# Four reorderings in a four-layer cross-attention kernel: a query chunk, a norm's transposes, MLP weight splits and a load

**Trace summary.** One profiled execution on the slowest core, in us unless ns is written; L12 is line 12 of the kernel. 1 busy time (PEld: TensorE's weight loads), 2 busy tenths in 40 slices (PEclk: granted clock), 3 DMA queues, 4 the chain that ended last, 5 costly groups with the idle time before them and its releaser, 6 DMA issues. The chain is left out here.

```text
span 547.1 us, 11115 instructions; the slowest of 8 cores (536.9 to 547.1 us)
## 1 busy us (share of the span) xinstructions
PE 501.8 (92%) x3853; PEld 395.9 (72%) x3853; DVE 381.6 (70%) x1033; ACT 319.2 (58%) x713; POOL 224.2 (41%) x308
## 2 busy tenths in 40 slices
PE   6899999999998699999997999999998898899886
PEld 6678899898887599998987786344446553667665
DVE  3499998899986788987785567678525881455325
ACT  3366766566754676666675444467754577254833
POOL 3067656655650676665487025142111023200530
PEclk8699999999999999999998998599999999989979
DMA  7941014121121011112200246201000010004000
GB/s 172 330 158 60 4 55 135 59 98 44 35 71 47 2 58 59 59 41 69 96 1 2 81 140 185 54 10 42 16 1 0 7 73 4 0 1 155 2 12 11
DMA packets 15755, 33.48 MB, mean 61 GB/s; under 512 B 2610, under 2 KB 7571, under 8 KB 15316
## 3 DMA queue, kind: packets, MB, share of 16 engines
q1 hardware_dynamic: 15268, 31.98, 18.8%
q10 hardware_dynamic: 432, 0.79, 0.6%
HBM read 29.76 MB, written 0.13 MB: 55 GB/s over the span
## 5 line engine op out<-in xcount | busy, mean ns | idle before, releaser
L456 POOL TENSOR_TENSOR probs<-probs,denom 128x512 f32<-128x512 f32 x64 | 66.7, 1042 | 56.8 <-DVE denom L862 56.5
L449 POOL TENSOR_TENSOR w_lo<-lent,w_hi 128x512 fp32r<-128x512 f32 x32 | 41.5, 1295 | 26.3 <-DVE w_hi L386 15.2
L851 DVE CUSTOM_DVE_ANT_0 junk<-bank,zeros,lk_logit 128x512 bf16<-128x512 f32 x64 | 47.6, 744 | 5.3 <-PE bank L35 3.6
L1617 DVE CUSTOM_DVE_ANT_0 l1masked<-bank,l1mask 128x512 f32<-128x512 f32 x64 | 41.5, 689 | 13.0 <-PE bank L1438 8.4
L728 ACT ACTIVATE probs<-bank,neg_max 128x512 f32<-128x512 f32 x64 | 44.0, 688 | 9.0 <-DVE neg_max L851 9.0
L868 DVE TENSOR_TENSOR pt_lo<-bank,pt_hi 128x512 fp32r<-128x512 f32 x64 | 43.6, 681 | 5.0 <-ACT pt_hi L739 4.9
L610 PE MATMUL bank<-ident,probs 128*128 128x128 f32 x256 | 39.5, 277 | 7.4 <-POOL probs L456 7.2
L1559 ACT ACTIVATE l1pt<-bank 128x512 f32<-128x512 f32 x64 | 34.7, 595 | 19.6 <-PE bank L1469 19.1
L739 ACT ACTIVATE pt_hi<-bank 128x512 fp32r<-128x512 f32 x64 | 38.1, 595 | 12.5 <-PE bank L610 12.5
L610 PEld LDWEIGHTS bank<-ident,probs 128*128 128x128 f32 x256 | 29.8, 141 | 15.7 <-POOL probs L456 11.8
L704 ACT ACTIVATE k_hi<-bank,cols 128x512 fp32r<-128x512 f32 x32 | 22.0, 688 | 31.2 <-PE bank L35 31.1
(11 more groups left out here) (417 smaller groups left out, 1592.1 us busy)
## 6 DMA issues: line engine op xcount, KB each, us to landing
lent<-in_kv_dram SPq DMA_DIRECT2D x15, 512.0 KB, 3.4
fcraw<-in_wq_dram SPq DMA_DIRECT2D x9, 256.0 KB, 4.4
wo_raw<-in_wo_dram SPq DMA_DIRECT2D x1, 2048.0 KB
wo_raw<-in_wo_dram SPq DMA_DIRECT2D x8, 256.0 KB, 3.7
fcraw<-in_fc_dram SPq DMA_DIRECT2D x2, 1024.0 KB, 7.7
fcraw<-in_l_w_dram SPq DMA_DIRECT2D x2, 1024.0 KB, 5.1
fcraw<-in_mlp_dram SPq DMA_DIRECT2D x2, 1024.0 KB, 6.3
fcraw<-in_wq_dram SPq DMA_DIRECT2D x1, 1536.0 KB, 19.2
```

The source lines that it names most:

```text
L449: pool.tensor_tensor(w_lo[:, p % 2, at:at + 2], raw, w_hi[:, p % 2, at:at + 2].bitcast(FP32), ALU.subtract).then_inc(w_split, 1)
L456: pool.tensor_tensor(probs[:, g % RING, :], probs[:, g % RING, :], denom[:, at].broadcast_to([P, S]), ALU.mult)\
L851: dve.tensor_tensor_reduce(out=junk[:, g % 2, :], in0=s_bank(g), in1=zeros[:].broadcast_to([P, S]), scale=-SC0, scalar=lk_logit[:, qt, h:h ...
L1617: dve.tensor_tensor_reduce(out=masked[:, n % 2:n % 2 + 1, :], in0=s_bank(n).rearrange("p (c k) -> p c k", c=1), in1=mask[:, qt:qt + 1, :], ...
```

**Old kernel.**

| what | before |
|---|---|
| median of 3 runs | 549.38 us (547.74 to 553.05) |
| the profiled execution's own time, and its span | 548.87 us, 547.1 us (slowest core, core 0) |
| spans of the 8 cores | 536.9 to 547.1 us |
| PE / DVE / ACT / POOL busy | 92% / 70% / 58% / 41% |
| mean granted clock, core 0 | 0.955 |
| mean of one L35 matmul (block 0, 256 columns) | 280 ns |

**Reference program.**

```python
# block 0: D=256, H=16, K=128, FF=1024, q rows 256, keys 512 (+1 learned key and value per head)
h = _layer_norm(x, ln1_scale, ln1_offset)
x = x + _cross_attention(h, ctx, wq1, bq1, wk1, ..., bias_k1, bias_v1)      # first pass
h = _layer_norm(x, ln2_scale, ln2_offset)
x = x + _cross_attention(h, ctx, wq2, bq2, wk2, ..., bias_k2, bias_v2)      # second pass
h = _layer_norm(x, ln_mlp_scale, ln_mlp_offset)
x = x + gelu(h @ w_fc1 + b_fc1) @ w_fc2 + b_fc2
# block 1 (L1): grouped attention with an additive mask, 32 heads of 8, 8 key heads, then a layer norm
# block 2: 16 heads, keys from a normed context; block 3: 32 latents attend, then an MLP
```

**Modification.** In the second pass the query chunk of its second pair goes from before the first slot into that slot (behind the scores of the third tile). The transposes of the normalised stream, its scaling and its split come one chunk sooner, ahead of the first instead of the second value chunk. The split of the last pair's query weights comes two slots sooner, the first MLP's weight splits start at slot 20 instead of 22 of the second pass (MLP weights are loaded once the last query weights are split). L1's first query load is issued before its second key load.

```diff
@@ slot_chunks(g)
-    if g == 0:
-        made.append(("q", 1))
+    if g % TILES0 == 0:
+        made.append(("q", p + 1))
...
-NEXT_CHUNKS = [[("k1", 0), ("v0", 0), ("v1", 0)], [("q", NP0 + 1)]]
+NEXT_CHUNKS = [[("k1", 0), ("v0", 0), ("v1", 0)], []]
...
         _kinds = [("k", _p + 2)], [("o", _p - 1)], [("o", _p) if _p % NP0 == NP0 - 1 else ("q", _p + 3)], [("v", _p + 2)]
+        if _p == PAIRS - 4:
+            _kinds = [("k", _p + 2), ("q", _p + 3)], [("o", _p - 1)], [], [("v", _p + 2)]
...
-MLP_HIGH = {TILES0 + 22 + i: i for i in range(8)}
-MLP_LOW = {TILES0 + 23 + i: i for i in range(8)}
+MLP_HIGH = {TILES0 + 20 + i: i for i in range(8)}
+MLP_LOW = {TILES0 + 21 + i: i for i in range(8)}
...
@@ block.tensor (normed_turned), block.scalar (scaled), block.vector (split_normed)
-                    if a and n == 3:
+                    if a and n == 2:
...
@@ L1, block.sync
             load_keys(0)
+            load_queries(0)
             load_keys(1)
-            load_queries(0)
             early.load_terms(sp)
```

**After the run.** The kernel now needs 0.6% less time.

| | before | after |
|---|---|---|
| median of 21 runs | 552.02 us (546.94 to 560.14) | 546.68 us (544.42 to 565.09) |
| ratio, 95% interval | | 0.994 (0.9917 to 0.9962) |
| span of the profiled execution, slowest core | 547.1 us (core 0) | 546.9 us (core 2) |
| granted clock of that core | 0.955 | 0.958 |

What follows compares the result with a forecast made beforehand. TensorE was taken to bound block 0, so only its few waits could be earned back. The terms, -0.7 - 2.5 + 0.3 - 0.1 = -3.0 us, gave 546.4 us, range 542.5 to 549.8.

Steps and rivals of the forecast that it cites:

- The last tile's wait: End of the second pass: with MLP splits two slots sooner, about 1.5 us of TensorE's 2.21 us wait goes.
- The clock behind it: Matmuls after that wait, at the second pass's end: 1 us gained if the clock then holds (0.41 instead of 0.28 us before).
- The two busier slots: Second-pass slots taking the moved work: bound by TensorE, with room on GpSimd and ScalarE; charged 0.3 us.
- the rival of some 551 us: GpSimd, with scaling and two splits per busier slot, falls behind; later tiles late, gain lost, some 551 us; no separate chance given.
- The query chunk in its slot: Start of the second pass: 0.7 of 2.36 us back, though the third tile's scores wait about 1.3 us for the first exponential.
- The transposes one chunk sooner: Start of the second pass: moves TensorE's first wait behind the second key chunk, two value chunks covering the rest; counted as nothing.
- L1's queries first: L1's start: queries arrive 0.7 us sooner, but the first mask product still waits for its terms' DMA; 0.1 us gained.

**Why the prediction was right, and which of its terms were not.**

The forecast was a gain of 3.0 us, half a per cent, and the measured one is 0.6% (0.4 to 0.8%). **The main cause is the end of the second pass: the first MLP's weight splits no longer delay its last tile.** With only those splits two slots sooner, and the last query split that lets them be loaded, the mean of all cores' spans fell from 543.0 to 540.5 us. With the whole change, the query split included, but the MLP splits at their old place it was 542.3 us, at a ratio of 1.0003 (0.9952 to 1.0053).

- *The last tile's wait, forecast -1.5 us:* -1.22 us on every core (4.28 to 3.06 us between the last two scalings). About 0.5 us was ScalarE copying MLP weights ahead of the exponential, and 0.7 us VectorE's one-column sum held up while GpSimd split MLP weights: 1.21 us, ended 0.02 us after the split did, where the same sum takes 0.16 us with no GpSimd operation beside it. The Trainium skill, "SBUF — State Buffer", section "SBUF: two separate sides", says that a VectorE operation with two SBUF inputs and a GpSimd operation that reads SBUF exclude each other for a whole instruction; the traces here agree, with those numbers.
- *The clock behind it, forecast -1 us if it holds:* the stretch behind the last tile took 9.1 instead of 7.6 us on the cores where the granted clock fell, so 1.5 us each. In the three profiles with the splits late, that is before the change, with the splits put back, and with the query chunk moved alone, it fell on 3, 7 and 7 cores of 8; in the two with the splits two slots sooner on none of 16. The term was right in kind and too small for a core that it hits.
- *The two busier slots, forecast +0.3 us:* +0.05 us. From tile 18 to tile 29 the pass took 44.74 before and 44.79 us after; the earlier query split took 0.98 us out of the first part and gave it back in the second. GpSimd did not fall behind in the slots with a scaling and two splits, so the rival of some 551 us had no ground.
- *The query chunk in its slot, forecast -0.7 us:* the first tile was scaled 1.66 us sooner, and the next three took 1.06 us longer, since the chunk's work on ScalarE and VectorE now stands between their exponentials and sums. With that part alone -1.69 and +1.06 us, so 0.6 us: right, as long as the clock stays up. The prediction named the new wait of the third tile's scores (1.30 us) and not the later ones of the fifth tile's scores (0.55 us) and of the next query chunk (1.07 us instead of 0.78).
- *The transposes one chunk sooner, forecast 0:* +0.10 us, and the step behind the 0 failed. It said that TensorE would wait 1.3 us for the norm's output behind the second key chunk and then have two value chunks to cover the rest. TensorE's transposes did not move: they stand between the two value chunks in both kernels, with no wait ahead of them. Only ScalarE's scaling and VectorE's split came sooner. The split was done 6.73 instead of 7.13 us after the stream update, but TensorE still waits 1.35 us ahead of the query chunk: that chunk takes its turn only when the first value chunk's low part is made, which the change put behind the stream's split on VectorE. The trace shows the releaser; a kernel without that order, or with the transposes moved too, was not tried.
- *L1's queries first, forecast -0.1 us:* 0. They are issued 0.7 us sooner on the core read here and its scores start 0.7 us sooner, but the first mask product stands at 18.34 us after L1's input copy instead of 18.33; TensorE's wait for the mask terms grew from 0.33 to 1.13 us.
- *The clock early in the pass, not in the sum:* the prediction weighed the clock at the pass's end alone. Behind the first tiles of the pass the granted clock falls too, to half, and what it costs up to tile 18 changed with the query chunk's place: 0.0 to 0.5 us with the chunk ahead of the tiles, 0.7 to 1.2 us with it in the first slot. It fell less often there with the chunk in the slot, on 8 of 24 cores instead of 17 of 24.

So the terms erred in both directions and nearly cancelled: the wait at the end 0.3 us too much, the busier slots 0.25 us too dear, the clock at the end 0.5 us too little on the cores concerned, the clock at the start left out. That the sum came within 0.3 us of the measured gain is in part luck. Without the clock a core's pass gained 1.67 us; with it, the mean pass of the two profiles gained 1.7 us, and no run divides the 3.3 us of the slowest core among the terms. What also stays open is how often the slowest core of the kernel before had the slow clock at the pass's end: 3 of 8 cores in its one profile, 14 of 16 in the two experiments with the same end.

**What to carry to other kernels.**

Work that only has to be done by some later stage is best put where the bottleneck engine is busy without gaps and the helpers have room, not in the last slots of a loop, where each slot is short and the chain from one engine to the next lies open: the same eight splits cost 0.05 us two slots sooner and 1.22 us, and often another 1.5 us of clock, at the end. A wait that disappears at a stage's start should be followed for some more tiles before it is counted: of 1.66 us, 1.06 us were given back three tiles later. Where lists fix the order on every engine, moving one entry ahead of another also moves what the second one releases; and a step that several engines share has to be looked up in each engine's list, as here the transposes stayed where they were.

**What the runs showed of the hardware.**

A VectorE sum of one column is shown as busy for 1.21 us, not as waiting, when GpSimd runs a split at the same time: the delay hides in the busy time of a tiny instruction, and only its length against 0.16 us elsewhere gives it away. It is no matter of the last tile alone: on core 0 before the change 42 of the 64 sums take over 0.3 us, and each of the 42 ends 0.01 to 0.02 us after a GpSimd operation ends.

At the end of the pass TensorE's granted clock fell to half behind a wait of 2.2 us on 17 cores of 24, behind one of 1.9 us on one core of 8, and behind one of 1.0 us on none of 16. Near the start of the pass it fell behind the 2.36 us wait for the first scaled tile on 17 cores of 24; with the query chunk in the first slot, where waits of 1.30, 0.55 and 1.07 us follow one another, it fell behind the last of them on 8 of 24. So a single wait's length does not decide it alone; what else does was not tested.
